# A node layout of eight rows to a partition, and paired transfers in the last stage of a two-layer graph network

**Profiler page.** The page is one execution under the profiler, slowest core; times in us unless marked ns, Lnnn a source line. Parts: engine busy times, 40 slices in busy tenths (PEclk is TensorE's granted clock), DMA queues, the critical chain, the costliest instruction groups (busy, mean ns, idle before and its releaser), DMA issues.

```text
span 2212.2 us, 47355 instructions
## 1 busy us (share of the span) xinstructions
PE 1427.5 (65%) x10302; PEld 1309.2 (59%) x10302; DVE 1478.8 (67%) x5824; ACT 1079.7 (49%) x3532; POOL 1507.3 (68%) x2020
## 2 busy tenths in 40 slices
PE   2098888888888566666655998888888888100000
PEld 2087777777777366566554987888888888000000
DVE  3087777777777188888883766555565565188886
ACT  1054444444444157767775545444454454066666
POOL 3067888778787456666664677777777776388876
PEclk7599999999999788999987999999999999555555
DMA  9956666666666578888874776676766776599996
GB/s 388 405 109 139 135 139 135 135 136 134 132 137 145 106 215 260 266 263 267 265 238 148 167 170 159 156 154 155 156 153 162 155 161 132 132 330 354 353 356 251
DMA packets 267990, 439.88 MB, mean 199 GB/s; under 512 B 34992, under 2 KB 145264, under 8 KB 264688
## 3 DMA queue, kind: packets, MB, share of 16 engines
q1 hardware_dynamic: 164400, 306.89, 43.2%
q0 software_dynamic: 75264, 67.79, 22.1%
q10 hardware_dynamic: 28224, 64.24, 7.7%
HBM read 235.50 MB, written 203.27 MB: 198 GB/s over the span
## 4 chain that ended last, share of the span: by engine, by line
POOL 28%; DMA 22%; issue 19%; PE 13%; DVE 6%; ACT 5%; SPq 4%; ACTq 1%; POOLq 0%; DVEq 0%
POOL table L459 13%; DMA table<-sums,row_all 9%; DMA tab<-table 7%; POOL xg L442 7%; DMA xg<-x_rows,src_all 3%; POOL half_rstd L495 3%; SPq L348 3%; DVE res L991 3%; ACT y L788 3%; DMA attrT<-in_attrT 3%; DVE stats L1000 2%; PE ps L590 1%; POOL gate L517 1%; PE ps L628 1%; PE ps L576 1%
## 5 line engine op out<-in xcount | busy, mean ns | idle before, releaser
L459 POOL DMA_INDIRECT table<-sums,row_all x392 | 631.3, 1610 | 351.5 <-ACT sums L742 161.8
L788 ACT ACTIVATE y<-res,shift,rstd 128x160 f32<-128x160 f32 x784 | 343.1, 508 | 233.4 <-POOL rstd L498 193.5
L727 ACT COPY msg<-ps 128x192 f32<-128x192 f32 (+1 forms) x196 | 57.4, 293 | 546.1 <-PE ps L609 541.0
L442 POOL DMA_INDIRECT xg<-in_x_rows,src_all x196 | 201.9, 1030 | 59.6 <-issue 58.4
L442 POOL DMA_INDIRECT xg<-x_rows,src_all x196 | 195.6, 998 | 68.2 <-issue 58.8
L934 DVE SCALAR_TENSOR_TENSOR x1g<-ps,a_all,x1g 128x160 f32<-128x160 f32 x392 | 132.5, 379 | 151.5 <-PE ps L629 151.2
L1000 DVE BATCH_NORM_STATS2 stats<-res 128x6 f32<-128x160 f32 x784 | 195.6, 311 | 4.6
L853 DVE TENSOR_TENSOR prod<-hs,ea_all 128x192 f32<-128x192 f32 x196 | 69.9, 357 | 190.2 <-ACT hs L702 187.9
L889 DVE TENSOR_TENSOR pe<-ps,ea_all 128x192 f32<-128x192 f32 x196 | 70.1, 358 | 166.6 <-ACT msg L727 134.0
L495 POOL TENSOR_TENSOR half_rstd<-var,minus_half 128x8 f32<-128x8 f32 x98 | 167.3, 1707 | 14.0
L590 PE MATMUL ps<-weights,midT 128*128 128x128 f32 (+1 forms) x784 | 165.4, 295 | 15.4 <-DVE msg L894 15.0
(11 more groups left out here) (114 smaller groups left out, 4782.0 us busy)
## 6 DMA issues: line engine op xcount, KB each, us to landing
tab<-table SPq DMA_DIRECT2D x98, 384.0 KB, 3.8
table<-zeros SPq DMA_DIRECT2D x24, 1536.0 KB, 37.4
table<-zeros SPq DMA_DIRECT2D x98, 324.0 KB
tab<-table SPq DMA_DIRECT2D x98, 324.0 KB, 5.1
x_rows<-y ACTq DMA_DIRECT2D x98, 320.0 KB, 3.1
x1g<-x_rows SPq DMA_DIRECT2D x98, 320.0 KB
base_rows<-x1g SPq DMA_DIRECT2D x98, 320.0 KB, 2.7
x1g<-base_rows SPq DMA_DIRECT2D x98, 320.0 KB, 4.8
```

The lines of the kernel that those rows point to most:

```text
L442: pool.indirect_dma_start(out=xg[j % RING][:, t, 0:width], out_offset=None, in_=rows, in_offset=bass.IndirectOffsetOnAxis(ap=src_all[:, at ...
L459: pool.indirect_dma_start(out=table[l], out_offset=bass.IndirectOffsetOnAxis(ap=row_all[:, at:at + 1], axis=0), in_=sums[j % 4][:, t, 0:W] ...
L788: last = nc.scalar.activation(y[u][:, t, :], res[u][:, t, :], ACT.Identity, scale=rstd[u][:, t:t + 1], bias=shift[u][:, t:t + 1])
```

**Old kernel.**

- median of 3 runs: 2219.08 us (2218.88 to 2225.33)
- profiled execution, its time: 2213.97 us
- profiled execution, its span: 2212.2 us
- busy share of the span: PE 65%, DVE 67%, ACT 49%, POOL (GpSimd) 68%
- transfers: 267,990 packets, 439.88 MB, mean 199 GB/s
- chain that ended last: POOL 28%, DMA 22%, issue 19%, PE 13%, DVE 6%, ACT 5%

**Task.**

```python
def _layernorm(x, axis=-1, eps=1e-05):
    m = jnp.mean(x, axis=axis, keepdims=True)
    v = jnp.var(x, axis=axis, keepdims=True)
    return (x - m) / jnp.sqrt(v + eps)
...
        # layer 1, for each edge: h of its source node times weights made from the edge
        mid0 = w0 * e0 * sh0
        mid1 = w3 * jnp.einsum('eum,em->eu', e1, sh1) / jnp.sqrt(3.0)
        ...
        cnt = jnp.clip(jax.ops.segment_sum(jnp.ones(edge_dst.shape, x.dtype), edge_dst, num_segments=n), 1.0)
        def smean(v):
            s = jax.ops.segment_sum(v, edge_dst, num_segments=n)
            return s / cnt.reshape((n,) + (1,) * (v.ndim - 1))
        ...
        alpha = scal @ Wa * a * inv96
        out_s = scal @ Wl2_s * a * inv96
        out_v = jnp.einsum('num,uv->nvm', vec, Wl2_v) * a[..., None] * inv96
        conv = jnp.concatenate([out_s, out_v.reshape(n, 3 * MUL1)], axis=1)
        return sc + alpha * conv
    x = _layernorm(x + _L0_gnn_ref(x, node_vec1, src, dst, edge_attr_4, edge_attr_64, ...))
    x = _layernorm(x + _L1_gnn_ref(x, node_vec1, edge_attr_16, edge_attr_4, src, dst, ...))
    return x
```

**Patch.** Two consecutive groups now share 1,024 consecutive rows: partition p holds rows 8p to 8p+7, the even group the first four of them and the odd group the last four. The arrays that the host prepares are laid out to match. Transfers of one group in the earlier stages move four rows of every eight. In the last stage one transfer moves both groups: the loads of `base_rows` and of the table, and the store of the output. There `y` has eight buffers, where it had four, and the two groups of a pair lie next to each other in SBUF.

```diff
--- before.py
+++ after.py
@@ -88,6 +88,19 @@
 
 
 RING = 8
+
+
+def rows_of_group(rows, m, u):
+
+    b = u % 2
+    return rows[bass.ds((m - b) * GROUP, 2 * GROUP), :].rearrange("(p r) c -> p r c", r=2 * T)[:, b * T:(b + 1) * T, :]
+
+
+def rows_of_both(rows, m):
+
+    return rows[bass.ds((m - 1) * GROUP, 2 * GROUP), :].rearrange("(p r) c -> p (r c)", r=2 * T)
+
+
 
 
 def program(nc, A, out):
@@ -177,10 +190,11 @@
 
         xT = four("xT", [M, GROUP])
         zT = four("zT", [T * V, P])
-        x1g = eight("x1g", [P, T, D])
+        x1g2 = [sb(f"x1g{h}", [P, 2, T, D]) for h in range(RING // 2)]
+        x1g = [x1g2[u // 2][:, u % 2, :, :] for u in range(RING)]
         x1z = two("x1z", [P, T, V])
         z1T = four("z1T", [P, 2, P])
-        tab2 = [sb(f"tab{h}", [P, 2, T * 192]) for h in range(RING // 2)]
+        tab2 = [sb(f"tab{h}", [P, 2, T * 192])[:, :, :] for h in range(RING // 2)]
         tab = [tab2[u // 2][:, u % 2, :].rearrange("p (t c) -> p t c", t=T) for u in range(RING)]
         gate = two("gate", [P, T, 96])
         res = eight("res", [P, T, D])
@@ -192,12 +206,13 @@
         shift2 = [sb(f"shift{h}", [P, 2 * T]) for h in range(RING // 2)]
         rstd = [rstd2[u // 2][:, u % 2 * T:(u % 2 + 1) * T] for u in range(RING)]
         shift = [shift2[u // 2][:, u % 2 * T:(u % 2 + 1) * T] for u in range(RING)]
-        y = four("y", [P, T, D])
+        y2 = [sb(f"y{h}", [P, 2, T, D]) for h in range(RING // 2)]
+        y = [y2[u // 2][:, u % 2, :, :] for u in range(RING)]
         small2 = [sb(f"small{h}", [P, 4, 2, T]) for h in range(RING // 2)]
 
 
         W1 = LAYERS[1]["ROW"]
-        tab1_2 = [w[:, :, 0:T * W1].rearrange("p g (t c) -> p g t c", c=W1) for w in tab2]
+        tab1_2 = [w.rearrange("p g c -> p (g c)")[:, 0:2 * T * W1].rearrange("p (g t c) -> p g t c", g=2, t=T) for w in tab2]
         tab1 = [tab1_2[u // 2][:, u % 2, :, :] for u in range(RING)]
 
         ps = ctx.enter_context(nc.psum_tensor("ps", [P, 8 * 512], F32))
@@ -291,6 +306,7 @@
         s_shift = sem("shift_ready")
         s_y = sem("y_ready")
         s_store = sem4("y_stored")
+        s_out = [sem(f"two_y_stored{h}") for h in range(RING // 2)]
         s_q1 = sem("count_step1")
         s_q2 = sem("count_step2")
         s_q3 = sem("count_step3")
@@ -360,15 +376,13 @@
                     v = u % 4
                     wait_count(sp, s_bstore[v], landed(g - 4, first_of(v, 4), 4))
                     sp.sem_inc(s_sptick, 1)
-                    sp.dma_start(x1g[v][:, :, :].rearrange("p t c -> p (t c)"),
-                                 x1_rows[bass.ds(m * GROUP, GROUP), :].rearrange("(p t) c -> p (t c)", t=T)).then_inc(s_nxT[v], 32)
+                    sp.dma_start(x1g[v][:, :, :], rows_of_group(x1_rows, m, u)).then_inc(s_nxT[v], 32)
 
                 def store_base(g, m, u):
 
                     v = u % 4
                     sp.wait_ge(s_z1, 2 * (g + 1 - NG))
-                    sp.dma_start(base_rows[bass.ds(m * GROUP, GROUP), :].rearrange("(p t) c -> p (t c)", t=T),
-                                 x1g[v][:, :, :].rearrange("p t c -> p (t c)")).then_inc(s_bstore[v], 16)
+                    sp.dma_start(rows_of_group(base_rows, m, u), x1g[v][:, :, :]).then_inc(s_bstore[v], 16)
 
                 assert NP == NG
                 if l == 1:
@@ -387,21 +401,26 @@
 
                 def load_base(g, m, u):
 
+                    if u % 2 == 0:
+                        return
                     wait_count(sp, s_res, g - 7)
                     sp.sem_inc(s_sptick, 1)
-                    sp.dma_start(x1g[u][:, :, :].rearrange("p t c -> p (t c)"),
-                                 base_rows[bass.ds(m * GROUP, GROUP), :].rearrange("(p t) c -> p (t c)", t=T)).then_inc(s_base[u], 16)
+                    sp.dma_start(x1g2[u // 2][:, :, :, :].rearrange("p g t c -> p (g t c)"), rows_of_both(base_rows, m)).then_inc(s_base[u], 16)
 
                 def load_table(g, m, u):
-                    if isinstance(m, int) and m == 0:
+                    if isinstance(m, int) and m == l:
 
                         for v in range(4):
                             sp.wait_ge(s_scat[v], stored((l + 1) * NP, v, 32))
 
+                    if l == 1 and u % 2 == 0:
+                        return
                     wait_count(sp, s_res, g - 7)
                     sp.sem_inc(s_sptick, 1)
-                    sp.dma_start(tab2[u // 2][:, u % 2, 0:T * W],
-                                 table[l][bass.ds(m * GROUP, GROUP), :].rearrange("(p t) c -> p (t c)", t=T)).then_inc(s_nx[u], 16)
+                    if l == 0:
+                        sp.dma_start(tab[u][:, :, :], rows_of_group(table[0], m, u)).then_inc(s_nx[u], 16)
+                    else:
+                        sp.dma_start(tab2[u // 2].rearrange("p g c -> p (g c)")[:, 0:2 * T * W], rows_of_both(table[1], m)).then_inc(s_nx[u], 16)
 
                 if l == 0:
                     run_stages(sp, 0, NG, 10, [(0, load_turned), (2, load_table)], RING)
@@ -412,8 +431,8 @@
                         sp.wait_ge(s_bstore[u], landed(2 * NG - 4 + (u - 2 * NG) % 4, first_of(u, 4), 4))
                     run_stages(sp, NG, NG, 10, [(0, load_base), (2, load_table)], RING)
 
-            for u in range(4):
-                sp.wait_ge(s_store[u], stored(2 * NG, u))
+            for h in range(RING // 2):
+                sp.wait_ge(s_out[h], 16 * len(range(first_of(2 * h + 1, RING), 2 * NG, RING)))
 
 
         @block.gpsimd
@@ -783,7 +802,11 @@
                 def normalise(g, m, u):
 
                     act.wait_ge(s_shift, g + 1)
-                    wait_count(act, s_store[u], landed(g - 4, u % 4, 4))
+                    if l == 0:
+                        wait_count(act, s_store[u], landed(g - 4, u % 4, 4))
+                    else:
+                        odd = u // 2 * 2 + 1
+                        wait_count(act, s_out[u // 2], landed(g + odd - u - RING, first_of(odd, RING), RING))
                     for t in range(T):
                         last = nc.scalar.activation(y[u][:, t, :], res[u][:, t, :], ACT.Identity,
                                                     scale=rstd[u][:, t:t + 1], bias=shift[u][:, t:t + 1])
@@ -791,11 +814,14 @@
 
                 def store(g, m, u):
 
+                    if l == 1 and u % 2 == 0:
+                        return
                     act.wait_ge(s_y, g + 1)
                     act.sem_inc(s_atick, 1)
-                    to = x1_rows if l == 0 else out
-                    act.dma_start(to[bass.ds(m * GROUP, GROUP), :].rearrange("(p t) c -> p (t c)", t=T),
-                                  y[u][:, :, :].rearrange("p t c -> p (t c)")).then_inc(s_store[u], 16)
+                    if l == 0:
+                        act.dma_start(rows_of_group(x1_rows, m, u), y[u][:, :, :]).then_inc(s_store[u], 16)
+                    else:
+                        act.dma_start(rows_of_both(out, m), y2[u // 2][:, :, :, :].rearrange("p g t c -> p (g t c)")).then_inc(s_out[u // 2], 16)
 
                 run_stages(act, l * NG, NG, 10, ([(0, gates), (7, store), (6, normalise)] if l == 0 else [(9, store), (8, normalise)]), RING)
 
@@ -976,15 +1002,15 @@
                         return
                     h = u // 2
                     q = small2[h]
-                    for v in (u - 1, u):
-                        dve.wait_ge(s_nx[v], landed(g + v - u, v, RING))
+                    dve.wait_ge(s_nx[u], landed(g, u, RING))
                     nc.vector.tensor_scalar(q[:, 0, :, :], tab1_2[h][:, :, :, 161], 1.0, None, ALU.max).then_inc(s_q1, 2)
                     dve.wait_ge(s_q1, g + 1 - NG)
                     nc.vector.reciprocal(q[:, 1, :, :], q[:, 0, :, :]).then_inc(s_q2, 2)
 
                 def table_row1(g, m, u):
 
-                    dve.wait_ge(s_base[u], landed(g, first_of(u, RING), RING))
+                    odd = u // 2 * 2 + 1
+                    dve.wait_ge(s_base[odd], landed(g + odd - u, first_of(odd, RING), RING))
                     dve.wait_ge(s_q5, g + 1 - NG)
                     wait_count(dve, s_y, g - 7)
                     for t in range(T):
@@ -1051,7 +1077,7 @@
     planar = np.concatenate([x[:, :S], x[:, S:].reshape(N, V, 3).transpose(0, 2, 1).reshape(N, 3 * V)], 1)
     padded = np.zeros((N_PAD, D), x.dtype)
     padded[:N] = planar
-    turned = padded.reshape(NG, P, T, D).transpose(0, 3, 2, 1).reshape(NG, D, GROUP)
+    turned = padded.reshape(NG // 2, P, 2, T, D).transpose(0, 2, 4, 3, 1).reshape(NG, D, GROUP)
     a_node = np.zeros(N_PAD, a.dtype)
     a_node[:N] = a[:, 0]
 
@@ -1065,7 +1091,7 @@
     arrays = {
         "x_rows": np.concatenate([planar, a], 1),
         "xT": turned[:, :M], "zT": turned[:, M:].reshape(NG, V, T, P).transpose(0, 2, 1, 3).reshape(NG, T * V, P),
-        "a_node": a_node.reshape(NG, P, T).transpose(1, 0, 2).reshape(P, NG * T),
+        "a_node": a_node.reshape(NG // 2, P, 2, T).transpose(1, 0, 2, 3).reshape(P, NG * T),
```

**Forecast.** The prediction took transfers to bound the last stage: 17 us saved by longer packets and 2 us by stores and fewer semaphore packets, less 3 us for pairing, so 16 us off 2219, giving 2203 us, range 2187 to 2221.

**After the run.** Change in run time: +0.83%.

The changed kernel takes 2238.4 us (median; 2229.39 to 2243.83), the kernel before, run beside it, 2218.98 us (2213.7 to 2225.33). The ratio is 1.0083, 95% interval 1.0063 to 1.0104: slower by 0.8%, where 2203 us (2187 to 2221) was forecast.

A forecast was written before the change was run, and what follows sets the result against it.

The forecast's parts named there:

- Transfers bound the stage: Last stage, layer 1's nodes: transfer engines busy 0.95 to 1.00 at 331 to 355 GB/s, so transfers set its time.
- 17 us from longer packets: Last stage's loads: rising from 21.1 to 25.9 GB/s an engine would save 34 us; half was credited, 17 us.
- 2 us from the stores and the fewer small packets: Last stage: the stores and fewer semaphore packets were credited with saving 2 us.
- Pairing costs 3 us: Last stage: loads wait for both groups of a ring slot and the last store is twice as long, about 3 us back.
- DVE has room: Last stage: DVE, busy 84% (83.92 of 100 us), leaves room for faster transfers.
- Earlier stages unmoved: Three earlier stages: only the pitch between a partition's pieces changes, and nothing of weight comes of it.
- The two rivals: Loads held by the memory's rate, near 2218 us, one chance in five; or sliced accesses breaking up, about 2260 us.
- The memory's rate: Last stage's loads held by memory (limit about 358 GB/s), not by packets: time stays near 2218 us, one chance in five.
- the sliced accesses: Earlier stages: three-dimensional accesses break into 640-byte rows, four packets for one, about 2260 us; slower in all had 0.14.

**Why the prediction was wrong.**

**The main cause.** In the last stage a closed loop sets the pace: DVE makes `res`, the residual rows of a group; only then the sync engine issues the next base load and, behind it, a table load; and DVE's first step on a pair of groups waits until that table has landed. One turn serves two pairs. The paired loads make the even group's bytes wait for the odd group's `res`, so 640 KB of base rows and 648 KB of table are issued behind one event, and the table lands 6.3 us after its issue instead of 5.1 (medians). In the middle of the stage a pair takes 6.16 us instead of 5.60, and the kernel 2238.4 instead of 2218.98 us. With the table load issued one pair earlier, and nothing else changed, the changed kernel takes 2187.55 us. With the loads alone put back to one group each, it takes 2217.95. With the even group's single loads only held back until the odd group's `res`, the kernel before takes 2251.21. How much of the later landing comes from the base load ahead, and how much from the table load's own double size, was not run apart.

**Transfers bound the stage: wrong, and the step that failed.** It was read from a busy share of 0.95 to 1.00 at 331 to 355 GB/s. The unpaired kernel with the earlier table load moved the same packets at 394 GB/s and took 2190.02 us. Its share was 1.03, so a share of 0.99 at 353 GB/s had not meant a full path. The wait of DVE for the table load, 75.1 us in 260, was in sight. Of it 39.2 us are a single wait as the stage begins; the other 35.9 say that loads came late, and not whether for want of bandwidth or because they were issued late. The chain of waits tells: it went from the landing through DVE and the sync engine's issue into the next landing.

On this the Trainium skill ("Perfetto Trace Analysis", Identifying the Most-Contended Engine) says that occupancy misleads for transfers, as there are 16 engines, and that one should judge by how much of the memory's rate is used. On the occupancy this case agrees: a share of 0.99 went with 353 GB/s in the kernel before, and one of 1.01 with 394 in the changed kernel with the earlier table load.

**17 us from longer packets: wrong.** The credit rested on the loads' 21.1 GB/s an engine beside 25.9 of the opening stretch, which mixes direction and queue depth with length. In the changed kernel the loads, with packets twice as long, moved 55.93 MB in 61.3% of 260 us on 16 engines, 21.9 GB/s an engine. With the table load one pair earlier it was 23.5 with 2.5 KB packets and 23.8 with 5 KB, and the two kernels took 2190.02 and 2187.55 us, with overlapping intervals. So the longer packets themselves brought little, and no time that these runs can tell.

**2 us from the stores and the fewer small packets: not to be told.** The kernel with the new layout and the paired store but single loads differs from the one before by a ratio of 1.0006 (0.9984 to 1.0027), and 2 us lie within that.

**Pairing costs 3 us: the right kind of cost, far too small.** "Loads wait for both groups" was named, and priced at 3 us for the whole stage together with the longer last store, which is 0.06 us a pair. It recurs with every pair: DVE's wait for the table grew from 0.76 to 1.31 us a pair in the middle of the stage, and the 49 pairs took 22.3 us more from their first step to the last one's in the profiled executions.

**DVE has room: right.** With the table load one pair earlier it worked 167 of 180 us, where it had worked 150.

**Earlier stages unmoved: right.** The same ratio of 1.0006 shows it, for that kernel has the new layout in all its stages.

**The two rivals: neither came.** The memory's rate did not hold the loads, for loads and stores together reached 394 GB/s. The Trainium skill ("HBM Reference", Specifications (TRN2)) says that a core streaming alone runs well above the 358 GB/s share that it has beside an active neighbour; the 394 GB/s of these runs on one core agree. So the 358 was no limit to reckon with here; measured by it, the 353 GB/s of the kernel before pass for a full path, which they were not. Nor did the sliced accesses break up, a rival whose 2260 us rested on no measured number: packets fell from 267,990 to 246,822, by 21,168. That is just the 3 x 98 x 128 / 2 = 18,816 data packets that pairing saves plus 3 x 49 x 16 = 2,352 of the packets under 512 bytes, of which the trace has 16 for each transfer. The slowdown came by a third way, which the prediction held for a small cost.

**What to carry to other kernels.**

Before a stage is called transfer-bound, follow its chain of waits through one or two turns: if it runs from a landing through compute to an issue and back to a landing, count how many tiles one turn serves, and divide the turn by that. In such a loop a longer transfer, or one that waits for two tiles, adds its latency to every turn. Here an earlier issue (one number, a lag of 2 made 0) was worth 1.1 to 1.2%, and the longer packets nothing that could be told. Try the earlier issue first, for it also shows whether the transfers can go faster.

**What the runs showed of the hardware.**

With packets of the same size the transfer engines showed a busy share of 0.99 at 353 GB/s and of 1.03 at 394. So the recorded time of a packet is not given by its size alone, and a share near 1 did not mean that no more could be moved. With the table load issued one pair earlier, rows of 2.5 KB and of 5 KB a partition both moved at 394 GB/s, loads and stores mixed, while DVE hardly waited for them: a rate that the transfers kept up with, and not shown to be their limit.
